# Three-operand VectorE instructions rewritten as two-operand ones in two stages of a graph network kernel

**Trace summary.** How to read it: one execution, slowest core, us unless ns; L and a number is a source line. 1 busy time by engine, 2 the same in 40 slices (tenths; PEclk the granted TensorE clock), 3 DMA queues, 4 the chain that set the end, 5 groups by cost and what they waited for, 6 DMA issues and landing times. The chain is left out here.

```text
span 7683.2 us, 113838 instructions
## 1 busy us (share of the span) xinstructions
PE 3085.7 (40%) x14164; PEld 2224.7 (29%) x14164; DVE 4866.2 (63%) x14883; ACT 1224.5 (16%) x3141; POOL 5373.5 (70%) x5181
## 2 busy tenths in 40 slices
PE   6653301111111111111111112138777775788776
PEld 1110001111111111111111111127666664666666
DVE  8966645545445455444554555668888886777798
ACT  0000000000000000000000001224444443444444
POOL 7777777777777777777777777767888887776000
PEclk7655555555555555555555555556666666777787
DMA  4433233333333343343333344544444443554554
GB/s 129 142 98 68 60 64 81 87 76 81 78 85 81 78 85 83 75 85 78 81 85 77 81 91 95 102 97 77 77 78 78 78 77 59 133 135 117 145 142 118
DMA packets 1240097, 697.98 MB, mean 91 GB/s; under 512 B 836746, under 2 KB 1101930, under 8 KB 1239268
## 3 DMA queue, kind: packets, MB, share of 16 engines
q0 software_dynamic: 215680, 193.40, 17.9%
q1 hardware_dynamic: 576559, 340.12, 15.3%
q10 hardware_dynamic: 447478, 161.13, 8.9%
HBM read 409.09 MB, written 304.10 MB: 93 GB/s over the span
## 5 line engine op out<-in xcount | busy, mean ns | idle before, releaser
L689 POOL DMA_INDIRECT got<-run_sums,idx x3528 | 3376.7, 957 | 1096.9 <-issue 1078.6
L1252 DVE TENSOR_TENSOR got<-got,weight 128x256 f32<-128x256 f32 x882 | 376.2, 427 | 1471.8 <-DMA got<-run_sums,idx 1470.4
L1168 DVE SCALAR_TENSOR_TENSOR sums<-sums,same,got 128x64 f32<-128x64 f32 x3528 | 1008.5, 286 | 397.6 <-DVE got L1254 39.4
L1681 PE MATMUL ps<-first_row_t 128*128 128x64 f32 x784 | 270.2, 448 | 1670.4 <-DVE first_row_t L1147 1662.3
L876 ACT ACTIVATE late<-sums,end 128x64 f32<-128x64 f32 x392 | 104.2, 336 | 4924.0 <-DVE sums L1168 4924.0
L1681 PE MATMUL ps<-late,first_row_t 128*128 128x64 f32 x784 | 270.0, 448 | 1299.6 <-DVE first_row_t L1147 1295.9
L758 POOL DMA_INDIRECT aggr_src<-xw,m_add x392 | 652.5, 1665 | 141.4 <-issue 88.5
L1681 PEld LDWEIGHTS ps<-first_row_t 128*128 128x128 f32 x784 | 196.5, 311 | 1744.1 <-DVE first_row_t L1147 1735.8
L1749 PE MATMUL ps<-lo_iota,hi_iota 128*128 128x392 f16 x1568 | 596.0, 389 | 0.0
L1681 PEld LDWEIGHTS ps<-late,first_row_t 128*128 128x128 f32 x784 | 196.4, 311 | 1373.2 <-DVE first_row_t L1147 1369.3
L1765 PEld LDWEIGHTS ps<-mean_h,xw 128*128 128x128 f32 x3136 | 552.4, 239 | 2.1 <-issue 2.0
(11 more groups left out here) (250 smaller groups left out, 7535.3 us busy)
## 6 DMA issues: line engine op xcount, KB each, us to landing
run_sums<-sums SPq DMA_DIRECT2D x882, 128.0 KB, 2.3
got<-run_sums,idx POOLq DMA_INDIRECT x3528
step_dst<-dst_vals ACTq DMA_DIRECT2D x392, 64.0 KB
late<-dst_vals ACTq DMA_DIRECT2D x392, 64.0 KB
dst_x<-step_sum ACTq DMA_DIRECT2D x784, 32.0 KB
aggr_src<-zeros ACTq DMA_DIRECT2D x28, 896.0 KB
totals<-xw SPq DMA_DIRECT2D x196, 128.0 KB, 2.2
src_x<-got SPq DMA_DIRECT2D x14, 896.0 KB, 3.8
```

Of the source, the lines that this page charges most:

```text
L689: pool.indirect_dma_start(got[b][:, t, :], None, table, OFF(ap=idx[b][:, t:t + 1], axis=0)).then_inc(gathered[b][t // CH], 16)
L1168: V.scalar_tensor_tensor(sums[b][:, t, :], prev, same[:, ds(g * U + t, 1)], rows_s[:, t - c * CH, :], ALU.mult, ALU.add).then_inc(scanned, 1)
L1252: V.tensor_tensor(rows_c, rows_c, bc(step_weight[:, at], D), ALU.mult).then_inc(scaled, 1)
L1681: M(ps_step[h % 2], step_hot[h % 2], step_x[h], start=True, stop=True).then_inc(step_mm, 1)
```

**Timings so far.**

| | before |
|---|---|
| time, median of 3 runs (us) | 7696.87 (7691.26 to 7699.68) |
| the profiled execution, its own time (us) | 7685.0 |
| its span in the profile (us) | 7683.2 |
| VectorE (DVE) busy over the span | 4866.2 us, 63% |
| GpSimd (POOL) busy over the span | 5373.5 us, 70% |
| ScalarE (ACT) busy over the span | 1224.5 us, 16% |
| 5120 to 6240 us, in the message stage: DVE, POOL, ACT busy of 1120 | 936.37, 893.53, 492.72 us |
| 6280 to 6880 us, mostly self stage: DVE, POOL, ACT busy of 600 | 426.88, 461.00, 243.82 us |
| 6900 to 7660 us, node stage: DVE, POOL, ACT busy of 760 | 633.24, 173.22, 352.24 us |

**Computes.**

```python
def step(h, _):                                   # 10 times
    agg = segment_sum(h[edge_src] * edge_weight[:, None], edge_dst, N_NODES)
    return (1.0 - ALPHA) * agg + ALPHA * x, None  # ALPHA = 0.1
...
x = _layernorm(x + h10)                           # eps 1e-5, over 64 features
...
def _mlp(x, layers):                              # eps 1e-6
    for W, b, g, beta in layers:
        x = _layernorm(relu(x @ W + b), g, beta)
    return x
h_nodes = _mlp(nodes, self_layers)
messages = _mlp(concatenate([nodes[s], e], axis=-1), msg_layers)
aggr = segment_sum(messages, r, N_NODES)
out = _layernorm(x + _mlp(h_nodes + eps * h_nodes + aggr, node_layers))
```

**Patch.** In the message and self stages each instruction `scalar_tensor_tensor` on 256 or 512 elements per partition becomes a `tensor_tensor`. For the two centring instructions the row sums are first multiplied by a tile of 1/64 in an instruction of 8 elements per partition of its own, and then subtracted. For the three that build the rows, the factor 1.1 on x is dropped, and the other summand comes divided by 1.1 from the last step (`LAST_SHARE` in `end9` and `carry`); the eps of that LayerNorm is divided by 1.21. `ln_step` has seven counts a round and not six. The small 64-element scans (L1411, L1435) and the node stage stay as they were.

```diff
+LAST_SHARE = (1.0 - ALPHA) / (1.0 + ALPHA)
...
-        LN = 6
+        LN = 7
...
-                link(V.tensor_scalar(end9[:, :], same_next[:, :], -(1.0 - ALPHA), 1.0 - ALPHA, ALU.mult, ALU.add))
+                link(V.tensor_scalar(end9[:, :], same_next[:, :], -LAST_SHARE, LAST_SHARE, ALU.mult, ALU.add))
...
-                share = 1.0 - ALPHA if isinstance(s, int) and s == K_STEPS - 1 else 1.0
+                share = LAST_SHARE if isinstance(s, int) and s == K_STEPS - 1 else 1.0
...
             def row_centre(at, rows_y, outs):
                 dve.wait_ge(ln_step, LN * (at - 1) + 2)
-                V.scalar_tensor_tensor(outs, bc(y_mn, D), -1.0 / D, rows_y, ALU.mult, ALU.add).then_inc(ln_step, 1)
+                V.tensor_tensor(y_mn, y_mn, mean_d[:, 0:1].to_broadcast([P, NS * Q]), ALU.mult).then_inc(ln_step, 1)
+                dve.wait_ge(ln_step, LN * (at - 1) + 3)
+                V.tensor_tensor(outs, rows_y, bc(y_mn, D), ALU.subtract).then_inc(ln_step, 1)
...
                     V.tensor_reduce(mn, u[b], AX.X, ALU.add).then_inc(mean_sum, NS)
+                    if net is not NODE:
+                        dve.wait_ge(mean_sum, 2 * n - NS)
+                        V.tensor_tensor(mn, mn, mean_d[:, 0:1].to_broadcast([P, NS * Q]), ALU.mult).then_inc(mean_sum, NS)
...
             def u_centre(net, x, b):
                 for m, n in both(net, x):
-                    dve.wait_ge(mean_sum, n)
-                    V.scalar_tensor_tensor(u[b], bc(mn, D), -1.0 / D, u[b], ALU.mult, ALU.add).then_inc(centred, NS)
+                    if net is NODE:
+                        dve.wait_ge(mean_sum, n + NODE[0])
+                        V.scalar_tensor_tensor(u[b], bc(mn, D), -1.0 / D, u[b], ALU.mult, ALU.add).then_inc(centred, NS)
+                    else:
+                        dve.wait_ge(mean_sum, 2 * n)
+                        V.tensor_tensor(u[b], u[b], bc(mn, D), ALU.subtract).then_inc(centred, NS)
...
-                    V.scalar_tensor_tensor(x_in[b][:, 0:Q, :], m_xs[b], 1.0 + ALPHA, x_in[b][:, 0:Q, :], ALU.mult, ALU.add)
+                    V.tensor_tensor(x_in[b][:, 0:Q, :], m_xs[b], x_in[b][:, 0:Q, :], ALU.add)
                     dve.wait_ge(tot_step, Q * (r + 1))
-                    V.scalar_tensor_tensor(x_in[b][:, Q:2 * Q, :], x_in[b][:, Q:2 * Q, :], 1.0 + ALPHA, m_tot[b],
-                                           ALU.mult, ALU.add).then_inc(ln_step, 1)
+                    V.tensor_tensor(x_in[b][:, Q:2 * Q, :], x_in[b][:, Q:2 * Q, :], m_tot[b], ALU.add).then_inc(ln_step, 1)
...
-                    V.scalar_tensor_tensor(e_x[b], e_agg[b], 1.0 + ALPHA, e_got[b][:, :, 0:D], ALU.mult, ALU.add).then_inc(ln_step, 1)
+                    V.tensor_tensor(e_x[b], e_agg[b], e_got[b][:, :, 0:D], ALU.add).then_inc(ln_step, 1)
```

More of the change, by code:

```diff
@@ L191, in build_program @@
         eps_out = sb("eps_out", [P, 1])
+        eps_row = sb("eps_row", [P, 1])
+        mean_d = sb("mean_d", [P, 1])
         zeros = sb("zeros", [P, D])
@@ L522, in msg_round @@
                     if later(r, 2):
-                        sp.wait_ge(ln_step, LN * (r - 2) + 3)
+                        sp.wait_ge(ln_step, LN * (r - 2) + 4)
                     sp.dma_start(m_run[b], run_g[LAST][:, at[0], :]).then_inc(m_rows[b], 16)
@@ L743, in msg_round @@
                     if later(r, 2):
-                        pool.wait_ge(ln_step, LN * (r - 2) + 3)
+                        pool.wait_ge(ln_step, LN * (r - 2) + 4)
                     passed()
@@ L878, in row_squares @@
             def row_squares(at, rows_y):
[L879 to L884, removed]
                 act.wait_ge(ln_step, LN * (at - 1) + 4)
@@ L887, in row_dev @@
                     act.wait_ge(ln_step, LN * (at - 2) + 5)
-                nc.scalar.activation(y_sd, y_v, ACT.Sqrt, bias=eps_out[:, 0:1], scale=1.0 / D).then_inc(ln_act, 1)
+                nc.scalar.activation(y_sq, rows_y, ACT.Square).then_inc(ln_act, 1)
+            def row_dev(at):
+                act.wait_ge(ln_step, LN * (at - 1) + 5)
+                if later(at, 2):
+                    act.wait_ge(ln_step, LN * (at - 2) + 6)
+                nc.scalar.activation(y_sd, y_v, ACT.Sqrt, bias=eps_row[:, 0:1], scale=1.0 / D).then_inc(ln_act, 1)
             def transposed_rows(net, x):
@@ L1323, in row_scale @@
             def row_scale(at, rows_y):
-                dve.wait_ge(ln_step, LN * (at - 1) + 5)
+                dve.wait_ge(ln_step, LN * (at - 1) + 6)
                 V.tensor_tensor(rows_y, rows_y, bc(y_rs, D), ALU.mult).then_inc(ln_step, 1)
@@ L1395, in _ @@
             link(V.memset(msum[1], 0.0))
+            link(V.memset(mean_d[:, :], 1.0 / D))
+            link(V.memset(eps_row[:, :], EPS_OUT / (1.0 + ALPHA) ** 2))
             dve.wait_ge(tail_got, 32)
```

**Predicted.** The prediction took the loop of VectorE and ScalarE, 13.7 us a round, as the bound. It summed 7697 + 59 (message stage) + 12 (self stage) = 7768 us, node stage unchanged, with a range of 7710 to 7800 us.

**Outcome.** Run time went up by 1.0%.

The changed kernel takes 7774.88 us (median of 4 runs, 7764.26 to 7785.74) against 7698.27 us before (median of 4 runs, 7691.26 to 7700.06). The ratio is 1.0101, with a 95% interval of 1.0082 to 1.0120: the change costs about 77 us.

What follows compares the result with a forecast made beforehand.

Steps and rivals of the forecast that it cites:

- VectorE with ScalarE sets the pace, not GpSimd: Message stage: the loop of VectorE and ScalarE, 13.7 us a round, is the bound; GpSimd is carried along.
- The long instructions get no shorter: Rewritten VectorE instructions keep their length: 0.68 us with a scalar for 512 elements, 683 ns as two-tensor.
- 0.6 us a message round: Message stage, VectorE's path: two added 8-element instructions and their waits cost 0.6 us a round, 59 us over 98 rounds.
- +12 us: Self stage: 0.6 us over 49 rounds would be 29 us, less some gather waiting shortened by a freer GpSimd.
- the relief of 17 us: Self stage: a freer GpSimd shortens some of VectorE's 54.4 us gather waits in 32 rounds, so +12 us, not 29 us.
- What the change does remove is a hindrance to GpSimd: Message stage: the gather under the second long scalar instruction takes 1.67 us against 0.98 us elsewhere; 0.7 us a round removed.
- The strongest way to the other side: Both stages: GpSimd is the real bound, about 103 us off 147 rounds, about 7594 us; chance 0.15 of faster by over 0.2%.

**Why the prediction was right in its sum, and where it was not.**

The prediction was 7768 us with 7710 to 7800 us; 7774.88 us was measured.

**The main cause.** The two multiplications of 8 elements per partition by 1/64, which the change adds to each round, lie on the loop of VectorE and ScalarE that sets the pace. With the centring changed alone the kernel took 7768.48 us; with all long instructions in the new form but the multiplications left out (it subtracts the sum and not the mean), 7697.18 us, against 7697.47 us for the kernel before. Each multiplication takes 0.167 us, but what it costs depends on its neighbours: with the two exchanged, so that the first one no longer reads the reduction just ahead of it, the kernel took 7750.85 us, 24 us less than the changed one.

**VectorE with ScalarE sets the pace, not GpSimd.** This was read from an idle time of 0.0 us ahead of the instructions that consume the gathers. It held: VectorE's path from the second reduction to the row centring grew by 0.55 us and the message round by 0.58 us. Had GpSimd set the pace before, some of the 0.55 us would have been hidden behind it. GpSimd's idle time rose, ahead of the scatter-adds from 141.4 to 186.6 us and ahead of the self stage's gathers from 127.4 to 177.8 us.

**The long instructions get no shorter.** Held: the inner centring took 686 ns with its scalar and 682 ns without.

**0.6 us a message round.** It was put together from 0.17 us for each multiplication and from starts 0.15 us behind a producer's end in place of 0.08 us ahead of it, and gave 59 us over the stage. Measured: 0.58 us a round, 56.1 us over 97 of its 98 rounds. The split was roughly right too: the first multiplication starts 0.78 us after the start of the reduction that it reads, 0.18 us later than an independent one, where 0.23 us was counted. Its wait behind the reduction's end was 0.11 us and not 0.15 us.

**The self stage was mis-sized.** The prediction took +12 us, since VectorE had waited 54.4 us for gathers in a stretch with 32 self rounds and a freer GpSimd should shorten that. Measured: +23.1 us, 0.48 us in each of 48 intervals. Two parts of that term were off, in opposite ways: the price of a round was 0.48 us and not 0.6 us (VectorE's path grew by 0.50 us here), and the relief of 17 us did not come at all. The trace of before shows what the 54.4 us were: 42.5 us stand ahead of the first two rounds of the stage, where GpSimd has only just begun to gather, and 11.9 us ahead of the next three. After its fifth round VectorE did not wait for gathers any more. What was to be shortened was the start of a stage and not a price per round; the changed kernel waits 54.2 us for gathers, ahead of the same five rounds. GpSimd did become freer there, and it brought nothing: the 392 gathers of the stage took 409.7 us where they had taken 439.6 us, and the stage grew all the same. These are the lines of the kernel before for the row building of the self stage, groups by line, 6430 to 6530 us and then 6530 to 7070 us:

```profile
L1498 DVE SCALAR_TENSOR_TENSOR xw<-xw 128x512 f32<-128x512 f32 x2 | 1.4, 693 | 42.5 <-DMA xw<-totals,e_idx 42.5
```

```profile
L1498 DVE SCALAR_TENSOR_TENSOR xw<-xw 128x512 f32<-128x512 f32 x46 | 31.6, 688 | 12.1 <-DMA xw<-totals,e_idx 11.9 <-issue 0.3
```

And these are the self stage's gathers on the pages of the kernel before and of the changed kernel:

```profile
L778 POOL DMA_INDIRECT xw<-totals,e_idx x392 | 439.6, 1121 | 127.4 <-issue 115.8
```

```profile
L781 POOL DMA_INDIRECT xw<-totals,e_idx x392 | 409.7, 1045 | 177.8 <-issue 112.3
```

**"What the change does remove is a hindrance to GpSimd" was wrong.** A gather ran for 1.67 us under a scalar centring against 0.98 us elsewhere, and the prediction put that down to the scalar form. With the centring in the two-tensor form, in the same place, the gather took 1.68 us. So the form was not what held it up. With what it collides is not fully shown. Both forms read two tensors from SBUF, but so does the scaling of the rows, and the gathers beside that took 0.99 us at most in all 67 cases of the kernel without the multiplications. The place of the long instruction within the gather may count; no run settles it. The Trainium skill, "SBUF — State Buffer", section "Who interferes with whom", says that a VectorE instruction with two SBUF inputs contends with a GpSimd instruction that reads SBUF, and that tensor_reduce never contends on trn2. The trace agrees in one place, 1.68 us under the subtraction and an ordinary 1.59 us for the scatter-add under the reduction; beside the scaling it shows no contention, 0.99 us, and there the measurement decides. By that rule the two forms do not differ, as was measured. In the message stage the error did not reach the time, because GpSimd was rightly held to be carried along; it fed the relief in the self stage.

**The strongest way to the other side** was GpSimd as the real bound and 7594 us. None of the five kernels with changed instructions came near it; the lowest median was 7691.48 us, with the row building changed alone.

**The sum came out 7 us low.** The message stage was put 3 us too high and the self stage 11 us too low; the two misses in the self stage partly cancelled, so that term was nearer than its working deserved.

**TensorE's clock was not held fixed in any run.** The changed kernel had a lower mean granted clock in the message stage, 0.59 of full speed against 0.68. But VectorE's waits for ScalarE did not grow (61.3 us ahead of the reciprocal before and after), and the longer path on VectorE leaves only 0.03 us of the round to explain.

**What to carry to other kernels.**

A scalar in a `scalar_tensor_tensor` is free where the two-tensor form has the same length (here 686 against 682 ns). Taking it out gained nothing here even where its work cost nothing elsewhere, as with the factor 1.1 that went into an earlier pass (7691.48 against 7697.47 us, a ratio of 0.9997 with 1 in its interval), and it lost 1% where it took an instruction more. Splitting off a tiny instruction costs its start after its producer's end and its consumer's start after its own, here 0.55 us for two of 0.167 us each. If such instructions are needed, put an independent one between each and its producer; here, parting one of the two gave back 24 us. And ask of every wait in a row whether it recurs each round or stands once at the start of a stage, by splitting the window.

**What the runs showed of the hardware.**

- An independent VectorE instruction starts 0.59 to 0.60 us after the start of a 512-element one of 0.67 us; one that needs its result starts 0.78 us after it. The 8-element product of 0.167 us was followed by the centring that consumes it after 0.20 us.
- A gather's issue on GpSimd took 1.67 to 1.68 us in place of 0.98 to 0.99 us where VectorE's inner centring started 0.13 to 0.14 us into it, with the scalar form and with the two-tensor form alike. Beside the scaling of the rows, which also has 512 elements and two SBUF inputs and mostly started 0.3 to 0.4 us into it, it stayed at 0.99 us. In the changed kernel the inner centring started 0.66 to 0.74 us into 86 of the gathers, and these took 1.40 to 1.48 us.
- In the message stage the mean granted clock of TensorE was 0.68 of full speed before and 0.59 after, and TensorE was busy for 1219.59 us where it had been 1035.78 us. It was 0.65 without the products, at an unchanged time for the stage, so this part of the drop cost nothing. The changed kernel was not run at the clock of before, so its share is argued and not shown; but the growth of the path on VectorE alone, 0.55 us a round, accounts for all but 0.03 us of the round's.
